# Far tiles of a sparse attention summed in one PSUM bank, far products and clips divided anew between VectorE and GpSimd

## The chip, the cores and the metric

The kernel runs on the 8 cores of one Trainium2 chip, in fp32. Each core computes 256 of the 2,048 tokens; the cores exchange nothing. The time is device microseconds of the slowest core. Each core has TensorE (matmul), VectorE, ScalarE, GpSimd and SyncE (which here only issues DMAs). They run their own instruction queues in order and wait for each other through semaphores.

## What is computed

`xn` is the layer norm of `x` (2,048 tokens, 128 channels). The result is `x + A(xn) + F(xn)`.

```python
# A: attention over fixed offsets, 16 heads of 8 channels, then a GELU FFN
OFFSETS = 0..32 and 48, 64, 96, 128, 192
scores = stack([(q * shift(k, d)).sum(-1) for d in OFFSETS]) * scale + pos_bias   # masked before the start
alpha = softmax(scores)
out = sum(alpha[i] * shift(v, d) for i, d in enumerate(OFFSETS))
x = x + (flat(out) * sigmoid(xn @ gate_w + gate_b)) @ out_w + out_b
A = x + gelu(ln(x) @ fc1_w + fc1_b) @ fc2_w + fc2_b

# F: eight experts, the best two weighted
gate = minimum(g, 7); up = clip(u, -7, 7)            # g, u = flat @ gate_up + bias
act = (up + 1) * gate * sigmoid(1.702 * gate)
F = sum over experts of w[e] * (act[e] @ down[e] + down_bias[e])
```

The offsets 0 to 32 are called near here, the five others far.

## The kernel before

A core holds its 256 tokens as two tiles of 128 (t = 0 and 1) and a halo of 256 tokens before them. Everything is written out by hand: one function for each engine, whose order in the code is the order of the queue, and semaphores named after what is done.

**Near part.** The scores of blocks of 32 queries against windows of 64 keys are matmuls on TensorE into four banks (b = 0 to 3). VectorE takes their maxima (`near_max`), ScalarE the exponentials, VectorE transposes the result (`near_transpose(b)`, L573, semaphore `probt_done`), and TensorE multiplies it by the values (`near_values(b)`, L874, 32 small matmuls for each b) into `O_NEAR`. GpSimd masks the maxima (L322) and TensorE brings them to token order (`maxima_to_tokens`, L861, `ntok_ps`), which VectorE reads as `N_TOK`.

**Far part.** For each token tile there are five shifted rows of keys and values in `kvf`. GpSimd multiplies queries by keys (`far_scores(t)`, L298, 640 elements in each partition), VectorE sums over the 8 channels of a head (`far_score_sum(t)`, L631), takes the maximum over the offsets (`nfar`, L637), joins it with the near maxima (`nall`, L642) and forms the joint differences (`expo`, L643 and L645). ScalarE's exponential of them (L455, `far_exp`) goes into the ninth column of `prod`, and the far values are multiplied by it (`far_values`): eight of the ten products (five offsets, two tiles) on VectorE (L650), two on GpSimd (L304). Tile 0's five products are then added up by TensorE as matmuls with the identity (`far_sum`, L845), in a corner of the bank that also has `N_TOK`; tile 1's by VectorE in a reduction (L663, `ofar`). VectorE scales the near part (L659), adds the far sums (L666, L669), takes the reciprocal of the weights' sum (L672) and writes `o` (L675), which TensorE transposes (L912).

**Experts.** `experts_in(e)` (L823) makes gate and up of expert e on TensorE, ScalarE brings them out (`up` L424, `th` L418), `up` is clipped (on GpSimd for the first POOL_CLIPS experts, L330, on VectorE for the others, L578), VectorE multiplies the two (`times_gate`, L588), GpSimd multiplies by the token's weight (`times_weight`, L312, eight times), TensorE applies `down` (L836). ScalarE loads a new function table ahead of the root of the second layer norm (L462, root at L465).

TensorE's order around the change is `near_values(2)`, `near_values(3)`, `maxima_to_tokens`, `experts_in(3)`, `experts_in(4)`, `open_sum` (L832, the bias rows of the experts' sum), `far_sum`, `experts_in(5)`, `experts_in(6)`, the transpositions of `o`, `experts_in(7)`, the output projection (L920, L923), the experts' `down`.

Of the kernel before, what the change touches and what calls it, by code (L numbers as in the profile page):

```python
# [10 lines left out]
TILES, OWN_TILES = COLS // 128, OWN // 128  # L11
HEADS, HD = 16, 8
# [7 lines left out]
HN = HD + 1  # L20
# [3 lines left out]
NFAR = len(FAR)  # L24
# [9 lines left out]

POOL_CLIPS = 2
CLOSED = -1e30
# [26 lines left out]
def build(nc, x_own, x_halo, xt, first_consts, w_first, w_gate, late_consts, router, gate_up, down, down_bias, fc1, fc2, out_w, out, w_rows):  # L63
# [3 lines left out]
    with ExitStack() as ctx:  # L67
        def sb(name, shape, dt=fp32):
            return ctx.enter_context(nc.sbuf_tensor(name, shape, dt))
# [64 lines left out]
        linv = sb("linv", [128, OWN_TILES, HEADS])  # L134
        ofar = sb("ofar", [128, HEADS, HN])
        o_sum = sb("o_sum", [128, OWN_TILES, HEADS, HN])
# [25 lines left out]
        def bank(b, c0=0, c1=512):  # L162
            return ps[:, 512 * b + c0:512 * b + c1]
# [9 lines left out]
        O_NEAR = bank(B_O, 0, OWN_TILES * HG * VB).rearrange("p (t n) -> p t n", t=OWN_TILES)  # L173
        FAR_SUM = bank(B_NTOK, 64, 64 + HEADS * HN)
        N_TOK = bank(B_NTOK, 0, OWN_TILES * HEADS).rearrange("p (t n) -> p t n", t=OWN_TILES)
# [5 lines left out]
                 "near_exp nmask_done probt_done v_ps v_done far_ps far_ev far_shift far_bias far_prod sfar_sum sfar_done ntok_ps expo_sh expo_done "  # L181
                 "far_exp far_pv far_pv_pool ofar_done far_sum_ps near_part o_add linv_done o_ps o_done o_tr mix_done attn_ps x1_read stats2 sd2_done rs2_done z2_done z2_tr h2_a "
                 "h2_b fc1_ps hid_done fc2_ps outs_ps sum_done y_done w_tr wt_done w_stored wrep_in0 wrep_in1 gu_ps u_done th_done "
# [3 lines left out]
        with nc.Block() as block:  # L187
# [44 lines left out]
            def _(pool):  # L232
                P = nc.gpsimd
# [60 lines left out]
                def far_scores(t):  # L294
                    pool.wait_ge(S["qtok_done"], 1)
                    pool.wait_ge(S["far_ev"], 2)
                    pool.wait_ge(S["far_shift"], 16 * 2 * len(SHIFTS))
                    P.tensor_tensor(heads_prod[:, t], q_tok[:, t, :].rearrange("p (h d) -> p h d", d=HD).unsqueeze(  # L298
                        1).to_broadcast([128, NFAR, HEADS, HD]), kvf[:, 4 * t + 2:4 * t + 2 + NFAR, 0, :].rearrange(
                            "p f (h d) -> p f h d", d=HD), ALU.mult).then_inc(S["far_prod"], 1)  # L300

                def far_values():
                    pool.wait_ge(S["far_exp"], 1)
                    P.tensor_tensor(heads_prod[:, 0, 3:5],  # L304
                                    prod[:, 0, 3:5, :, HD].unsqueeze(3).to_broadcast([128, 2, HEADS, HD]),
                                    kvf[:, 5:7, 1, :].rearrange("p f (h d) -> p f h d", d=HD), ALU.mult
                                    ).then_inc(S["far_pv_pool"], 1)

                def times_weight(e):
# [9 lines left out]
                far_scores(0)  # L319

                pool.wait_ge(S["near_max"], SC_BANKS)
                P.tensor_tensor(nmax_m[:].rearrange("p s g j -> p (s g) j"),  # L322
                                nmax[:].rearrange("p s g -> p (s g)").unsqueeze(2).to_broadcast([128, BLOCKS * HG, J]),
                                cb[:, C_JM:C_JM + J].unsqueeze(1).to_broadcast([128, BLOCKS * HG, J]), ALU.mult
                                ).then_inc(S["nmask_done"], 1)
                far_scores(1)

                for e in range(POOL_CLIPS):
                    pool.wait_ge(S["u_done"], e + 1)
                    P.tensor_scalar(up[:, e, :], up[:, e, :], 1.0 - LIMIT, 1.0 + LIMIT, ALU.max, ALU.min  # L330
                                    ).then_inc(S["u_clip_pool"], 1)
                pool.wait_ge(S["sfar_done"], 1)
                far_values()
                for e in range(EXPERTS):
# [144 lines left out]
            def _(dve):  # L479
# [91 lines left out]
                def near_transpose(b):  # L571
                    dve.wait_ge(S["near_exp"], b + 1)
                    V.transpose(prob_t[:, SC_BLOCKS * b:SC_BLOCKS * b + SC_BLOCKS].rearrange("p s g w -> p (s g w)"),  # L573
                                prob[:, b, :]).then_inc(S["probt_done"], 1)

                def clip(e):
                    dve.wait_ge(S["u_done"], e + 1)
                    V.tensor_scalar(up[:, e, :], up[:, e, :], 1.0 - LIMIT, 1.0 + LIMIT, ALU.max, ALU.min  # L578
                                    ).then_inc(S["u_clip"], 1)
# [53 lines left out]
                far_score_sum(0)  # L633
                near_transpose(3)
                far_score_sum(1)
# [9 lines left out]
                V.tensor_tensor(expo[:, :, NFAR, :], nall[:], N_TOK, ALU.subtract).then_inc(S["expo_sh"], 1)  # L645
                clip(2)
                dve.wait_ge(S["far_exp"], 1)

                def far_values(t, n):
# [4 lines left out]

                far_values(0, 3)
                far_values(1, NFAR)
                dve.wait_ge(S["expo_done"], 1)
# [3 lines left out]
                                ).then_inc(S["near_part"], 1)  # L661
                dve.wait_ge(S["far_pv"], 2)
                V.tensor_reduce(ofar[:], prod[:, 1].rearrange("p f h n -> p h n f"), AX.X, ALU.add).then_inc(S["ofar_done"], 1)  # L663
                dve.wait_ge(S["near_part"], 1)
                dve.wait_ge(S["far_sum_ps"], 1)
                V.tensor_tensor(o_sum[:, 0], o_sum[:, 0], FAR_SUM.rearrange("p (h n) -> p h n", n=HN), ALU.add  # L666
                                ).then_inc(S["o_add"], 1)
                dve.wait_ge(S["ofar_done"], 1)
                V.tensor_tensor(o_sum[:, 1], o_sum[:, 1], ofar[:], ALU.add).then_inc(S["o_add"], 1)  # L669
                clip(3)  # L670
                dve.wait_ge(S["o_add"], 2)
                V.reciprocal(linv[:], o_sum[:, :, :, HD]).then_inc(S["linv_done"], 1)  # L672
# [53 lines left out]
            def _(pe):  # L726
# [111 lines left out]

                def far_sum():

                    pe.wait_ge(S["expo_sh"], 1)
                    pe.wait_ge(S["far_pv"], 1)
                    pe.wait_ge(S["far_pv_pool"], 1)
                    for f in range(NFAR):
                        last = E.matmul(FAR_SUM, ident, prod[:, 0, f].rearrange("p h n -> p (h n)"), start=(f == 0),  # L845
                                        stop=(f == NFAR - 1), skip_group_check=True)
                    last.then_inc(S["far_sum_ps"], 1)
# [52 lines left out]
                near_values(2)  # L900
                near_values(3)
                maxima_to_tokens()
                experts_in(3)
                experts_in(4)
                open_sum()
                far_sum()
                experts_in(5)
                experts_in(6)

                for n, t in enumerate((1, 0)):  # L910
                    pe.wait_ge(S["o_done"], n + 1)
                    last = E.transpose(bank(B_OT, 128 * t, 128 * t + 128), o[:, t, :], ident)  # L912
                last.then_inc(S["o_tr"], 1)
                experts_in(7)
                pe.wait_ge(S["mix_done"], 1)
# [115 lines left out]
```

## Time and profile before

| | us |
|---|---|
| median of 3 runs | 46.29 (46.22 to 47.65) |
| the profiled execution | 46.09 |
| its span, slowest core, first to last instruction | 44.2 |
| spans of the eight cores | 43.7 to 44.2 |

| engine | busy us | share of the span |
|---|---|---|
| TensorE, matmuls | 36.7 | 83% |
| VectorE | 32.5 | 74% |
| ScalarE | 28.4 | 64% |
| GpSimd | 23.0 | 52% |

The busy shares are means over stages with different limits; in the stage of the change, 21 to 33 us, the timeline has to be read. The time that the execution takes beyond its span, 1.9 us here, lies ahead of the first instruction and behind the last.

In the profile PE is TensorE's matmul, PEld its weight load, DVE VectorE, ACT ScalarE, POOL GpSimd. A fp32 matmul shows as two records. Rows of different lines can overlap a little at their ends, since an engine issues its next instruction before the last one's result is written.

### The profile page before, as it was taken

To read this page: it belongs to the slowest core of one execution; us is meant where nothing else is said; L and a number is where in the kernel's file an instruction comes from. 1 tells how busy PE (TensorE), PEld (TensorE's weight loads), DVE (VectorE), ACT (ScalarE), POOL (GpSimd) and SP (SyncE) were. 2 spreads that over 40 slices of the span, in tenths; PEclk is the share of its full clock that TensorE was granted. 3 is DMA by queue.
4 is the path that set the end of the run, shared out by engine and by line. 5 is a ranking of instruction groups with operands and counts; after the bars stand their busy time and mean duration, and the time that the engine had idled before them with its cause. 6 is when DMAs were issued, how large, how long until landed. Compare 5 with 4: busy or idle time off the path is not lost.

```text
span 44.2 us, 1055 instructions; the slowest of 8 cores (43.7 to 44.2 us)
## 1 busy us (share of the span) xinstructions
PE 36.7 (83%) x370; PEld 26.3 (60%) x370; DVE 32.5 (74%) x88; ACT 28.4 (64%) x67; POOL 23.0 (52%) x43
## 2 busy tenths in 40 slices
PE   0999589999996999499999959979988828999800
PEld 0323046788884868099698449837953224889600
DVE  2003995799979799999689699999999998304310
ACT  0940339799599579999930999993991864690000
POOL 5700429975008899899997440007799266500000
PEclk9999999999999999999999999999999999999999
DMA  0399279898829996698314995740000000000021
GB/s 0 55 331 242 52 214 242 161 188 239 348 101 209 260 250 117 145 278 209 125 51 159 282 297 161 104 145 30 9 0 0 0 0 0 7 15 0 0 70 49
DMA packets 3622, 5.69 MB, mean 129 GB/s; under 512 B 528, under 2 KB 2592, under 8 KB 3616
## 3 DMA queue, kind: packets, MB, share of 16 engines
q1 hardware_dynamic: 3328, 5.42, 48.4%
q10 hardware_dynamic: 288, 0.20, 1.5%
q8 instruction: 3, 0.05, 0.7%
q14 instruction: 3, 0.02, 0.3%
HBM read 4.55 MB, written 0.14 MB: 106 GB/s over the span
## 4 chain that ended last, share of the span: by engine, by line
DVE 40%; PE 21%; ACT 14%; issue 8%; DMA 7%; POOL 4%; POOLq 0%; DVEq 0%
DMA xo<-in_x_own 7%; PE ps L937 4%; PE ps L946 4%; ACT vbd L432 4%; ACT prob L411 4%; DVE th L588 3%; DVE prod L650 3%; PE ps L836 3%; DVE kvf L551 2%; ACT prob L402 2%; DVE kbd L545 2%; PE ps L744 2%; DVE z L706 2%; DVE sfar L631 2%; PE ps L823 2%
## 5 line engine op out<-in xcount | busy, mean ns | idle before, releaser
L312 POOL TENSOR_TENSOR act_w<-th,w_rep 128x256 f32<-128x256 f32 x8 | 6.2, 786 | 6.6 <-DVE th L588 6.6
L823 PE MATMUL ps<-xn_t,gu 128*128 128x256 f32 x32 | 8.0, 389 | 0.0
L823 PEld LDWEIGHTS ps<-xn_t,gu 128*128 128x128 f32 x32 | 5.7, 189 | 0.7
L731 PE MATMUL ps<-warm 128*128 128x512 bf16 x12 | 4.5, 536 | 1.2 <-DVE warm L491 1.2
L836 PE MATMUL ps<-act_w,down_sb 128*128 128x256 f32 x16 | 4.7, 399 | 0.3 <-POOL act_w L312 0.2
L787 PE MATMUL ps<-kbd,qm 128*128 128x256 f32 x16 | 3.9, 388 | 0.4 <-ACT ps L357 0.4
L588 DVE SCALAR_TENSOR_TENSOR th<-th,up 128x256 f32<-128x256 f32 x8 | 4.1, 546 | 0.1
L424 ACT ACTIVATE up<-ps,up_bias 128x256 f32<-128x256 f32 x8 | 3.7, 482 | 0.8 <-PE ps L823 0.8
L418 ACT ACTIVATE th<-ps,wa 128x256 f32<-128x256 f32 x8 | 3.7, 494 | 0.0
L836 PEld LDWEIGHTS ps<-act_w,down_sb 128*128 128x128 f32 x16 | 2.7, 189 | 1.7 <-POOL act_w L312 1.5
L731 PEld LDWEIGHTS ps<-warm 128*128 128x128 bf16 x12 | 1.5, 132 | 3.4 <-issue 1.6
L787 PEld LDWEIGHTS ps<-kbd,qm 128*128 128x128 f32 x16 | 2.9, 189 | 1.0 <-ACT qm L386 0.6
L298 POOL TENSOR_TENSOR prod<-q_tok,kvf 128x640 f32<-128x640 f32 x2 | 3.1, 1550 | 0.2 <-DMA kvf<-kvf 0.2
L573 DVE STREAM_TRANSPOSE prob_t<-prob 128x512 f32<-128x512 f32 x4 | 2.8, 694 | 0.4 <-ACT prob L411 0.4
L874 PE MATMUL ps<-vbd,prob_t 128*32 128x36 f32 x128 | 2.3, 200 | 0.7 <-ACT vbd L432 0.7
L874 PEld LDWEIGHTS ps<-vbd,prob_t 128*32 128x32 f32 x128 | 2.0, 112 | 1.3 <-ACT vbd L432 1.0
L562 DVE TENSOR_REDUCE nmax<-ps 128x8 f32<-128x512 f32 x4 | 2.7, 669 | 0.0
L503 DVE BATCH_NORM_STATS2 stats<-xo 128x6 f32<-128x128 f32 x2 | 0.5, 286 | 2.9 <-DMA xo<-in_x_own 2.9
L402 ACT ACTIVATE prob<-prob 128x512 f32<-128x512 f32 x3 | 1.9, 631 | 0.8 <-DVE prob L567 0.7
L473 ACT ACTIVATE hid<-ps,wa 128x256 f32<-128x256 f32 x4 | 1.8, 473 | 0.8 <-PE ps L937 0.8
L357 ACT COPY ps<-ca 128x512 f32<-128x512 f32 x4 | 2.2, 594 | 0.0
L330 POOL TENSOR_SCALAR up<-up 128x256 f32<-128x256 f32 x2 | 2.1, 1066 | 0.2
(137 smaller groups left out, 84.3 us busy)
## 6 DMA issues: line engine op xcount, KB each, us to landing
gu<-in_gate_up SPq DMA_DIRECT2D x2, 512.0 KB, 9.0
w_rep<-w_rows SPq DMA_DIRECT2D x2, 512.0 KB, 5.9
kvf<-kvf SPq DMA_DIRECT2D x3, 192.0 KB, 3.0
down_sb<-in_down SPq DMA_DIRECT2D x1, 512.0 KB, 7.0
fc_sb<-in_fc SPq DMA_DIRECT2D x2, 256.0 KB, 6.6
ca<-in_first_consts SPq DMA_DIRECT2D x1, 256.0 KB, 6.0
wa<-in_w_first SPq DMA_DIRECT2D x1, 211.0 KB, 3.5
cl<-in_late_consts SPq DMA_DIRECT2D x1, 196.0 KB, 6.9
```

The costliest lines, as they stand in the source:

```text
L298: P.tensor_tensor(heads_prod[:, t], q_tok[:, t, :].rearrange("p (h d) -> p h d", d=HD).unsqueeze(1).to_broadcast([128, NFAR, HEADS, HD]), ...
L312: P.tensor_tensor(act_w[:, e, :], th[:, e, :], w_rep[:, e, :], ALU.mult).then_inc(S["act_done"], 1)
L402: A.activation(prob[:, b, :], prob[:, b, :], ACT.Exp).then_inc(S["near_exp"], 1)
L418: A.activation(th[:, e, :], bank(B_GU[e % len(B_GU)], 0, OWN), ACT.Gelu_apprx_sigmoid, bias=col(C_GU + 2 * e)).then_inc(S["th_done"], 1)
L424: A.activation(up[:, e, :], bank(B_GU[e % len(B_GU)], OWN, 2 * OWN), ACT.Identity, bias=up_bias[:, e:e + 1]).then_inc(S["u_done"], 1)
L573: V.transpose(prob_t[:, SC_BLOCKS * b:SC_BLOCKS * b + SC_BLOCKS].rearrange("p s g w -> p (s g w)"), prob[:, b, :]).then_inc(S["probt_done" ...
L588: V.scalar_tensor_tensor(out=th[:, e, :], in0=th[:, e, :], scalar=TOP, in1=up[:, e, :], op0=ALU.min, op1=ALU.mult).then_inc(S["gu_act"], 1)
L731: last = E.matmul(bank(b), warm[:, 0:128], warm[:], start=True, stop=True, skip_group_check=True)
L787: last = E.matmul(sc[b][:, i].rearrange("p g w -> p (g w)"), qm[:, s].rearrange("p j r -> p (j r)"), kbd[:, :, BLOCK * s:BLOCK * s + WINDO ...
L823: last = E.matmul(bank(B_GU[e % len(B_GU)], OWN * half, OWN * half + OWN), gu[:, e, INNER * half:INNER * half + INNER], xn_t[:], start=Tru ...
L836: return E.matmul(bank(B_ACC, 0, OWN), down_sb[:, e, :], act_w[:, e, :], start=False, stop=(e == EXPERTS - 1), skip_group_check=True)
L874: last = E.matmul(O_NEAR[32 * g:32 * g + 32, t, VB * hg:VB * hg + VB], prob_t[:, s, hg, BLOCK * half:BLOCK * half + BLOCK], vbd[:, s + hal ...
```

## The change

Tile 1's five products are added up by TensorE too, beside tile 0's in the same bank; the reduction on VectorE and its buffer `ofar` are gone, and the two additions of far sums become one over both tiles. GpSimd takes three of the ten far products (one of tile 0, two of tile 1) and four clips (experts 0 to 3) in place of two, and makes both far score products in a row, ahead of the masked maxima. VectorE's last near transposition stands behind the joint differences. On TensorE the maxima go ahead of `near_values(3)`, which stands behind `experts_in(3)`, and `experts_in(6)` stands behind the transpositions of `o`.

```diff
-POOL_CLIPS = 2
+POOL_CLIPS = 4
-        FAR_SUM = bank(B_NTOK, 64, 64 + HEADS * HN)
+        FAR_SUM = bank(B_NTOK, 64, 64 + OWN_TILES * HEADS * HN)
...
-                def far_values():
+                def far_values(t, f):
+
                     pool.wait_ge(S["far_exp"], 1)
-                    P.tensor_tensor(heads_prod[:, 0, 3:5],
-                                    prod[:, 0, 3:5, :, HD].unsqueeze(3).to_broadcast([128, 2, HEADS, HD]),
-                                    kvf[:, 5:7, 1, :].rearrange("p f (h d) -> p f h d", d=HD), ALU.mult
-                                    ).then_inc(S["far_pv_pool"], 1)
+                    P.tensor_tensor(heads_prod[:, t, f:NFAR],
+                                    prod[:, t, f:NFAR, :, HD].unsqueeze(3).to_broadcast([128, NFAR - f, HEADS, HD]),
+                                    kvf[:, 4 * t + 2 + f:4 * t + 2 + NFAR, 1, :].rearrange("p f (h d) -> p f h d", d=HD),
+                                    ALU.mult).then_inc(S["far_pv_pool"], 1)
...
                 far_scores(0)
 
+                far_scores(1)
                 pool.wait_ge(S["near_max"], SC_BANKS)
...
-                far_scores(1)
-
-                for e in range(POOL_CLIPS):
+
+                def clip(e):
...
-                pool.wait_ge(S["sfar_done"], 1)
-                far_values()
+                clip(0)
+                far_values(0, 4)
+                far_values(1, 3)
+                for e in range(1, POOL_CLIPS):
+                    clip(e)
                 for e in range(EXPERTS):
                     times_weight(e)
...
                 far_score_sum(0)
-                near_transpose(3)
                 far_score_sum(1)
...
-                clip(2)
+                near_transpose(3)
                 dve.wait_ge(S["far_exp"], 1)
...
-                far_values(0, 3)
-                far_values(1, NFAR)
+                far_values(0, 4)
+                far_values(1, 3)
...
-                dve.wait_ge(S["far_pv"], 2)
-                V.tensor_reduce(ofar[:], prod[:, 1].rearrange("p f h n -> p h n f"), AX.X, ALU.add).then_inc(S["ofar_done"], 1)
                 dve.wait_ge(S["near_part"], 1)
-                dve.wait_ge(S["far_sum_ps"], 1)
-                V.tensor_tensor(o_sum[:, 0], o_sum[:, 0], FAR_SUM.rearrange("p (h n) -> p h n", n=HN), ALU.add
+                dve.wait_ge(S["far_sum_ps"], OWN_TILES)
+                V.tensor_tensor(o_sum[:], o_sum[:], FAR_SUM.rearrange("p (t h n) -> p t h n", t=OWN_TILES, n=HN), ALU.add
                                 ).then_inc(S["o_add"], 1)
-                dve.wait_ge(S["ofar_done"], 1)
-                V.tensor_tensor(o_sum[:, 1], o_sum[:, 1], ofar[:], ALU.add).then_inc(S["o_add"], 1)
-                clip(3)
-                dve.wait_ge(S["o_add"], 2)
+                dve.wait_ge(S["o_add"], 1)
...
-                def far_sum():
+                def far_sum(t):
 
                     pe.wait_ge(S["expo_sh"], 1)
-                    pe.wait_ge(S["far_pv"], 1)
-                    pe.wait_ge(S["far_pv_pool"], 1)
+                    pe.wait_ge(S["far_pv"], t + 1)
+                    pe.wait_ge(S["far_pv_pool"], t + 1)
+                    w = HEADS * HN
                     for f in range(NFAR):
-                        last = E.matmul(FAR_SUM, ident, prod[:, 0, f].rearrange("p h n -> p (h n)"), start=(f == 0),
-                                        stop=(f == NFAR - 1), skip_group_check=True)
+                        last = E.matmul(FAR_SUM[:, w * t:w * t + w], ident, prod[:, t, f].rearrange("p h n -> p (h n)"),
+                                        start=(t == 0 and f == 0), stop=(f == NFAR - 1), skip_group_check=True)
                     last.then_inc(S["far_sum_ps"], 1)
...
                 near_values(2)
-                near_values(3)
                 maxima_to_tokens()
                 experts_in(3)
+                near_values(3)
                 experts_in(4)
                 open_sum()
-                far_sum()
+                far_sum(0)
+                far_sum(1)
                 experts_in(5)
-                experts_in(6)
 
                 for n, t in enumerate((1, 0)):
...
                 last.then_inc(S["o_tr"], 1)
+                experts_in(6)
                 experts_in(7)
```

What VectorE's queue holds from the first far score sum to `o`, before (`prob_t` is the near transposition, `up` a clip, `prod` the far values, `ofar` the reduction):

```order
L631 TENSOR_REDUCE sfar<-prod 128x80
L573 STREAM_TRANSPOSE prob_t<-prob 128x512
L631 TENSOR_REDUCE sfar<-prod 128x80
L637 TENSOR_REDUCE nfar<-sfar 128x32
L642 TENSOR_TENSOR nall<-ps,nfar 128x32
L643 TENSOR_TENSOR expo<-sfar,nall 128x2x80
L645 TENSOR_TENSOR expo<-nall,ps 128x2x16
L578 TENSOR_SCALAR up<-up 128x256
L650 TENSOR_TENSOR prod<-prod,kvf 128x48x8
L650 TENSOR_TENSOR prod<-prod,kvf 128x80x8
L659 TENSOR_TENSOR o_sum<-ps,expo 128x288
L663 TENSOR_REDUCE ofar<-prod 128x144
```

The same place in VectorE's queue of the changed kernel, up to the one addition of far sums (its line numbers are a few higher):

```order
L635 TENSOR_REDUCE sfar<-prod 128x80 x2
L640 TENSOR_REDUCE nfar<-sfar 128x32
L645 TENSOR_TENSOR nall<-ps,nfar 128x32
L646 TENSOR_TENSOR expo<-sfar,nall 128x2x80
L648 TENSOR_TENSOR expo<-nall,ps 128x2x16
L577 STREAM_TRANSPOSE prob_t<-prob 128x512
L653 TENSOR_TENSOR prod<-prod,kvf 128x64x8
L653 TENSOR_TENSOR prod<-prod,kvf 128x48x8
L662 TENSOR_TENSOR o_sum<-ps,expo 128x288
L667 TENSOR_TENSOR o_sum<-o_sum,ps 128x288
```

The transposition has moved from between the two score sums to behind the differences, where a clip stood; the reduction and a second clip are no longer there.

TensorE's queue of the changed kernel from the third near block to the transpositions of `o` (near blocks write `ps` from `vbd,prob_t`, experts from `xn_t,gu`, maxima from `nmax_m,cl`, far additions from `prod,xo`):

```order
L873 MATMUL ps<-vbd,prob_t 32x36 x16
L860 MATMUL ps<-nmax_m,cl 32x16 x8
L821 MATMUL ps<-xn_t,gu 128x256 x2
L873 MATMUL ps<-vbd,prob_t 32x36 x16
L821 MATMUL ps<-xn_t,gu 128x256 x2
L830 MATMUL ps<-w_t,db 128x256
L844 MATMUL ps<-prod,xo 128x144 x10
L821 MATMUL ps<-xn_t,gu 128x256 x2
L911 MATMUL ps<-xo,o 128x128 x2
```

And before:

```order
L874 MATMUL ps<-vbd,prob_t 32x36 x32
L861 MATMUL ps<-nmax_m,cl 32x16 x8
L823 MATMUL ps<-xn_t,gu 128x256 x4
L832 MATMUL ps<-w_t,db 128x256
L845 MATMUL ps<-prod,xo 128x144 x5
L823 MATMUL ps<-xn_t,gu 128x256 x4
L912 MATMUL ps<-xo,o 128x128 x2
```

The fourth near block has moved behind an expert, with its wait for the last transposition; there are ten far additions in place of five, and one expert in place of two stands between them and the transpositions of `o`.

## Rows read from the trace of the kernel before

**Rows 1.** Spans and clock: the core, its span, mean granted clock of TensorE

```profile
core 2: 44.2 us, clock 1.000
...
core 4: 44.2 us, clock 1.000
```

**Rows 2.** Chain that ended last, core 4: start us, length us, what

```profile
28.23 0.30 DVE o_sum L666
...
29.24 0.30 DVE o L675
...
33.21 0.34 DVE x L690
```

**Rows 3.** Timeline, core 4, VectorE: start, length, instruction, count, [idle before it, releaser]

```profile
21.43 0.71 DVE L573 STREAM_TRANSPOSE prob_t<-prob 128x512 f32<-128x512 f32 x1 [0.44 <-ACT prob L411]
22.25 0.90 DVE L631 TENSOR_REDUCE sfar<-prod 128x80 f32<-128x720 f32 x1
23.19 0.43 DVE L637 TENSOR_REDUCE nfar<-sfar 128x32 f32<-128x160 f32 x1
...
23.88 0.33 DVE L643 TENSOR_TENSOR expo<-sfar,nall 128x160 f32<-128x160 f32 x1
...
24.86 1.77 DVE L650 TENSOR_TENSOR prod<-prod,kvf 128x384 f32<-128x384 f32 x2 [0.35 <-ACT prod L455]
26.55 0.44 DVE L659 TENSOR_TENSOR o_sum<-ps,expo 128x288 f32<-128x288 f32 x1
26.92 1.39 DVE L663 TENSOR_REDUCE ofar<-prod 128x144 f32<-128x720 f32 x1
...
28.86 0.35 DVE L672 RECIPROCAL linv<-o_sum 128x32 f32<-128x32 f32 x1
...
29.66 0.75 DVE L588 SCALAR_TENSOR_TENSOR th<-th,up 128x256 f32<-128x256 f32 x2
...
31.06 2.15 DVE L588 SCALAR_TENSOR_TENSOR th<-th,up 128x256 f32<-128x256 f32 x3
```

**Rows 4.** Timeline, core 4, TensorE (two records for each large matmul)

```profile
21.82 1.04 PE L874 MATMUL ps<-vbd,prob_t 128*32 128x36 f32 x58
...
22.78 0.28 PE L861 MATMUL ps<-nmax_m,cl 128*32 128x16 f32 x10
23.00 2.00 PE L823 MATMUL ps<-xn_t,gu 128*128 128x256 f32 x8
24.92 0.69 PE L832 MATMUL ps<-w_t,db 8*128 8x256 f32 x2
26.09 1.46 PE L845 MATMUL ps<-prod,xo 128*128 128x144 f32 x10 [0.48 <-POOL prod L304]
27.40 1.89 PE L823 MATMUL ps<-xn_t,gu 128*128 128x256 f32 x8
...
30.86 0.71 PE L920 MATMUL ps<-outw,mix_t 128*128 128x128 f32 x4
```

**Rows 5.** Timeline, core 4, GpSimd

```profile
19.83 0.41 POOL L322 TENSOR_TENSOR nmax_m<-nmax,wa 128x128 f32<-128x128 f32 x1
20.19 1.54 POOL L298 TENSOR_TENSOR prod<-q_tok,kvf 128x640 f32<-128x640 f32 x1
21.84 2.21 POOL L330 TENSOR_SCALAR up<-up 128x256 f32<-128x256 f32 x2
24.97 0.98 POOL L304 TENSOR_TENSOR prod<-prod,kvf 128x256 f32<-128x256 f32 x1 [0.93 <-ACT prod L455]
```

**Rows 6.** Timeline, core 4, ScalarE, table load and root

```profile
31.89 1.28 ACT L462 ACT_TABLE_LOAD   x1
...
34.38 0.20 ACT L465 ACTIVATE sd<-mv 128x2 f32<-128x2 f32 x1 [0.99 <-DVE mv L697]
```

**Rows 7.** Timeline, core 2, TensorE, inside the third near block

```profile
22.41 0.91 PE L874 MATMUL ps<-vbd,prob_t 128*32 128x36 f32 x50 [0.50 <-issue]
```

**Rows 8.** Waits, core 2, VectorE: who for whom, us in total, times, longest

```profile
DVE nall L642 <- PE ps L861: 0.4, 1, 0.4
```

More of the change, by code:

```diff
@@ L134, in build @@
         linv = sb("linv", [128, OWN_TILES, HEADS])
-        ofar = sb("ofar", [128, HEADS, HN])
         o_sum = sb("o_sum", [128, OWN_TILES, HEADS, HN])
@@ L181, in build @@
                  "near_exp nmask_done probt_done v_ps v_done far_ps far_ev far_shift far_bias far_prod sfar_sum sfar_done ntok_ps expo_sh expo_done "
-                 "far_exp far_pv far_pv_pool ofar_done far_sum_ps near_part o_add linv_done o_ps o_done o_tr mix_done attn_ps x1_read stats2 sd2_done rs2_done z2_done z2_tr h2_a "
+                 "far_exp far_pv far_pv_pool far_sum_ps near_part o_add linv_done o_ps o_done o_tr mix_done attn_ps x1_read stats2 sd2_done rs2_done z2_done z2_tr h2_a "
                  "h2_b fc1_ps hid_done fc2_ps outs_ps sum_done y_done w_tr wt_done w_stored wrep_in0 wrep_in1 gu_ps u_done th_done "
```

## The prediction

> **What bounds the kernel now.** I first read the spans of the cores: the slowest, cores 2 and 4, both have 44.2 us at full granted clock [rows 1], so no stray core and no throttle sets the time. Then the chain that ended last: it goes through the addition of the far sum on VectorE at 28.23, the normalized attention output `o` at 29.24 and the residual sum `x1` at 33.21 [rows 2] (on VectorE's own timeline `x1` starts some 0.1 earlier, since instructions overlap at their ends). The timeline of VectorE shows why: from the exponents (24.86) on it has hardly a gap. It makes eight of the ten far products (1.77 us), scales the near part, adds up tile 1's far values in a reduction of 1.39 us, and then goes to the reciprocal and to `o` [rows 3]. TensorE meanwhile stands still before tile 0's five additions (0.48 us, for GpSimd's product) [rows 4]. So the limit from 24.8 to 33.2 is VectorE; TensorE has a little slack, and that slack is what the change spends.
>
> I count the kernel's path in three joints: (a) the exponents, (b) `o`, (c) from `o` to the end. Behind `o` the order on VectorE is the same before and after: `o`, two gate products, mix, a clip, three gate products, `x1`. A shift of `o` therefore goes to the end of the kernel one for one, if nobody else is late there (looked at below).
>
> **Part 1: the exponents come earlier.** GpSimd makes the second score product directly behind the first. The mask product that stood between them began at 19.83 and held the second product back to 20.19 [rows 5]; that one now ends at 21.73 - 0.36 = 21.37. VectorE no longer puts a transposition in front of the second score sum, so the sum starts at 21.41 in place of 22.25. Sum to joint maximum 0.94, maximum to differences 0.69 [rows 3]: the differences start at 23.05, if TensorE has delivered the maxima to tokens. TensorE does them behind one near block now, not two: 64 near matmuls took from 21.82 to about 22.76, so half is 0.47; with the maxima (0.2) it is through at 22.5 and the result usable some 0.35 later, 22.85 [rows 4]. The two arrive together. Gain at this joint: 0.8 us. ScalarE's exponential follows it (24.0 for 24.83).
>
> **Part 2: the last transposition.** It waits behind the differences: start 23.05 + 0.33 = 23.4, length 0.71, end 24.1; before, it ended at 22.14 [rows 3]. VectorE pays nothing for it, since it would wait for the exponential there anyway. Who waits for it is TensorE: the last near block stands behind the fourth expert and ahead of the fifth. TensorE starts expert 3 at 22.6 and is done at 23.55 (two experts took 23.00 to 24.92, so 0.96 each [rows 4]). Then it stands until 24.15, with everything queued behind: near block 0.47 and 0.12 of changeover, expert 4 0.96, the opening of the sum 0.55 (its 0.69 less the tail). The first far addition can thus start at 24.15 + 0.59 + 0.96 + 0.55 = 26.25, where it was free to start at 25.5 and did at 26.09.
>
> **Part 3: ten additions on TensorE.** Five took from 26.09 to 27.40 up to the next group, 1.31, each of the ten records 0.12 apart, and their result came 0.16 behind that [rows 4]. Ten additions: 1.31 + 1.22 = 2.53. End: 26.25 + 2.53 + 0.16 = 28.95.
>
> **Part 4: the products.** VectorE does 512 and 384 elements per partition, GpSimd 128 and 256. Before, VectorE did 1,024 in 1.77 and GpSimd 256 in 0.98 at the same time [rows 3, 5]. At those rates VectorE needs 1.55 and GpSimd 1.5 (0.98, and for 128 elements the mask product's 0.41 to half of 0.98). Bounds: 1.5 if they overlap, 2.1 if they only alternate. From 24.05 that is ready at 25.6 to 26.15; tile 0 is needed at 26.25, tile 1 at 27.5. So this edit costs nothing; the cover is TensorE's lateness, and without it the bound would be 26.15.
>
> **Part 5: VectorE's additions and clips.** Gone: the reduction (1.39), one of two additions, two clips. The new sum of 288 elements with one operand in PSUM is not in the trace by itself; the near part has that form, 0.44 long and 0.37 to the next start [rows 3]. Bounds 0.30 (the half-sized addition [rows 2]) and 0.44; I take 0.37, the nearest row's spacing. Reciprocal to `o` was 0.38 (28.86 to 29.24 [rows 2, 3]). But VectorE has nothing to do from about 26.1 until 28.95: the time freed there is idle time. `o` starts at 28.98 + 0.37 + 0.38 = 29.73, against 29.24: **0.5 us later**. The moved clips cost GpSimd 1.1 each [rows 5]: from 26.1 to 29.4, in its idle stretch before the weights' products; their readers come after 30.
>
> **Behind `o`.** TensorE now has two experts behind the transpositions, not one: the attention matmuls move from 30.86 to 30.86 + 0.5 + 0.9 = 32.3 and are through 0.7 later, 33.0; `x1` is due at 33.13 + 0.5 = 33.6, so it hides by 0.6. ScalarE's last gate value comes 0.9 + 0.5 later, so its table load starts at 33.3 (31.89 before) and it is free at 34.8; the root it must then take is due at 34.38 + 0.5 = 34.9 [rows 6]. Hidden by 0.1 only: the tightest cover.
>
> **Other cores.** Core 2 is as slow as core 4 [rows 1], but by another road: in its near block TensorE stops for 0.50 us with nothing to wait for (22.41 [rows 7]), and VectorE waits 0.4 for the maxima [rows 8]. That pause stands a few matmuls into the third near block, in TensorE's order ahead of everything that is moved, so I expect it again. The 50 matmuls behind it took until about 23.15, so the 25 or so left of the block end at 22.8, the maxima at 23.0, usable at 23.3: 0.45 later than on core 4. Before, that was half hidden under the transposition and the second score sum; now the differences, the transposition, the late near block and all additions hang on it one behind the other. Such a core loses 0.5 + 0.45 = 0.95.
>
> **The sum.** Core 4: the last far addition on VectorE started at 28.23, now at 28.98, +0.75 (first addition on TensorE +0.16, five more +1.22; against that -0.63, since the finished far sum no longer waits, as it did from 27.55 to 28.23, for VectorE's reduction). From there to `o` it was 1.01, now 0.37 + 0.38 = 0.75, -0.26. Together +0.5; on a core with the pause +0.95. Span 44.2 + 0.95 = 45.15. The profiled execution took 46.09, the median is 46.29, 0.2 above it: 46.29 + 0.95 = 47.24, stated as 47.2.
>
> **A rule of the Trainium skill against the trace.** First the rows: two gate products took 0.75 us (29.66) and three took 2.15 (31.06), while GpSimd was multiplying. But during the second clip of GpSimd (until 24.05) the differences on VectorE, begun at 23.88, took no more than their usual 0.33 [rows 3, 5]. The page "SBUF — State Buffer", section "Who interferes with whom", says that a VectorE instruction with two SBUF inputs and a GpSimd instruction that reads SBUF exclude each other for the whole instruction, clips included. By that the three clips until 29.4 would stop `o` if it came before them; as it comes at 29.7, the rule gives the same 47.2. It bites only in the third rival.
>
> **Rivals.** (1) *The pause does not matter*: it is absent on all cores, or hidden. Then the slowest core loses what core 4 does, 0.5: 46.8. TensorE's queue may also be tighter than I took it: two experts behind one another took 1.89 less the 0.16 tail, 0.87 each [rows 4], and the opening could take half of 0.87; the first addition then starts at 26.05, and the loss is 0.3: 46.6. For it: core 4 is without the pause; against: core 2. (2) *ScalarE's table loads become the end*: their cover is 0.1. If experts 6 and 7 are through 0.4 later than reckoned, the root and all behind it come 0.3 later still: 47.5. Against: no queue ahead of them is longer than counted. (3) *Faster*: TensorE is not late. If its additions could start when the products allow (tile 0 at 25.0, tile 1 at 26.15), they end at 26.15 + 1.31 + 0.16 = 27.6 and `o` starts at 28.4, 0.85 earlier: 45.4. That takes an earlier transposition: each 0.1 that the first addition starts before 26.25 gives 0.1 back, and at 25.75 the kernel is as fast as before. The differences cannot start before the second score product is there, 21.37, so I see no such 0.5. And there the clips (26.1 to 29.4) would lie over `o`; if they exclude it, up to 1.0 is lost again.
>
> **Numbers.** Pause and late additions 0.55 (47.2, own range 46.9 to 47.4); rival 1 0.3; rival 2 0.1; rival 3 0.05. Range for eight in ten: 46.5 to 47.5, which takes in rival 1's tighter queue and rival 2. Two per cent, about what a measurement of this kernel can tell from no change, is 0.93 us, the line is at 47.22: the main case sits on it. I split it, 0.3 above and 0.25 below; rival 2 is above, rival 1 below, of rival 3 a fifth (with the clips in the way) below. Slower 0.4, same 0.56, faster 0.04.
>
> **What would show it.** Right: exponential near 24.0 on core 4; an idle stretch of TensorE ahead of the last near block, released by the transposition; the twenty far records from 26.2 to 28.9 without a gap; VectorE idle for 2.5 us or more, released by TensorE; `o` at 29.7, on core 2 near 30.2; `x1` 3.9 behind `o` as before. Wrong: TensorE waiting for far products, the far sum ready before 28.4, a score difference later than 23.4 without a pause on that core, or ScalarE's root waiting for its table.

## The result and the profile after

| | before | changed |
|---|---|---|
| median, us | 46.36 (46.22 to 47.65, 4 runs) | 47.47 (47.30 to 48.72, 4 runs) |
| ratio | | 1.024 (95%: 1.018 to 1.030) |
| profiled execution, us | 46.09 | 47.38 |
| spans of the cores, us | 43.7 to 44.2 | 44.7 to 45.6 |

The changed kernel is slower, by 1.1 us in the medians; the interval leaves open whether by more than 2%. Some executions of any of these kernels take over 1.5% longer than its fastest, and the ratios leave such slow runs out, the medians do not.

The first two lines of the changed kernel's page: its span, then busy time, share of the span and instructions of each engine.

```profile
span 45.6 us, 1074 instructions; the slowest of 8 cores (44.7 to 45.6 us)
...
PE 38.6 (85%) x380; PEld 27.9 (61%) x380; DVE 30.4 (67%) x84; ACT 28.6 (63%) x67; POOL 26.0 (57%) x46
```

VectorE is 2.1 us less busy than before (32.5), TensorE 1.9 and GpSimd 3.0 more. The work went where it was sent, and the kernel became slower. The chain that ended last, core 6 (start, length, what), says why:

```profile
23.84 0.63 DVE prob_t L577
...
24.52 0.71 PE ps L873 x32
25.23 1.06 PE ps L821 x4
26.29 0.62 PE ps L830 x2
26.92 2.66 PE ps L844 x20
...
29.67 0.47 DVE o_sum L667
```

From the late transposition to the one addition, the end goes through TensorE's queue: near block, expert, opening, ten additions. Before, it was VectorE's row from 24.86 to 28.86 [rows 2, 3]. VectorE's timeline of the same core (start, length, instruction, count, [idle before it, releaser]):

```profile
23.42 0.33 DVE L646 TENSOR_TENSOR expo<-sfar,nall 128x160 f32<-128x160 f32 x1
...
23.76 0.70 DVE L577 STREAM_TRANSPOSE prob_t<-prob 128x512 f32<-128x512 f32 x1
24.40 1.39 DVE L653 TENSOR_TENSOR prod<-prod,kvf 128x512 f32<-128x512 f32 x2
25.72 0.44 DVE L662 TENSOR_TENSOR o_sum<-ps,expo 128x288 f32<-128x288 f32 x1
29.67 0.46 DVE L667 TENSOR_TENSOR o_sum<-o_sum,ps 128x288 f32<-128x288 f32 x1 [3.51 <-PE ps L844]
30.16 0.35 DVE L670 RECIPROCAL linv<-o_sum 128x32 f32<-128x32 f32 x1
30.55 0.49 DVE L673 TENSOR_TENSOR o<-o_sum,linv 128x128 f32<-128x128 f32 x2
...
34.45 0.41 DVE L688 TENSOR_TENSOR x<-ps,xn_b 128x256 f32<-128x256 f32 x1
```

The whole gain stands in one bracket: VectorE is through with its part at 26.16 and waits 3.51 us for TensorE. On TensorE's timeline the same stretch has no hole but one, 0.42 ahead of the last near block, which waits for the transposition:

```profile
24.52 0.71 PE L873 MATMUL ps<-vbd,prob_t 128*32 128x36 f32 x32 [0.42 <-DVE prob_t L577]
25.16 1.13 PE L821 MATMUL ps<-xn_t,gu 128*128 128x256 f32 x4
26.22 0.69 PE L830 MATMUL ps<-w_t,db 8*128 8x256 f32 x2
26.85 2.72 PE L844 MATMUL ps<-prod,xo 128*128 128x144 f32 x20
29.40 1.03 PE L821 MATMUL ps<-xn_t,gu 128*128 128x256 f32 x4
```

GpSimd's timeline, same core, with the far score products, the three far products and the last three clips:

```profile
18.58 3.05 POOL L297 TENSOR_TENSOR prod<-q_tok,kvf 128x640 f32<-128x640 f32 x2
...
24.45 1.88 POOL L304 TENSOR_TENSOR prod<-prod,kvf 128x128 f32<-128x128 f32 x2 [1.14 <-ACT prod L459]
26.41 3.34 POOL L330 TENSOR_SCALAR up<-up 128x256 f32<-128x256 f32 x3
```

**A common zero.** The cores do not start alike: GpSimd's first far score product begins between 17.80 and 18.58 on the eight cores, and before between 17.77 and 18.31, on core 4 at

```profile
18.31 1.56 POOL L298 TENSOR_TENSOR prod<-q_tok,kvf 128x640 f32<-128x640 f32 x1 [0.20 <-DMA kvf<-kvf]
```

Everything in dispute lies behind it. So from here on I give distances from its start, as the middle of the cores on which TensorE's pause of [rows 7] is absent; from core to core they repeat within some 0.15. (In single executions of the experiments one core starts as late as 20.33; its span grows by that, and the distances do not.) By them `o` moved from 10.93 (29.24 - 18.31) to 11.97 (30.55 - 18.58), by 1.04, and the kernel's end from 25.9 to 26.9. That is the 1.1 of the medians but for the scatter of the starts.

### The profile page after: what moved, and what is told of

Its sections match the earlier page's. It is cut to its first block, busy times and chain, and to the rows that moved or that the text cites. A ratio compares the mean times of both kernels' runs of the same rounds, so it can differ in the third digit from the quotient of the medians.

```text
span 45.6 us, 1074 instructions; the slowest of 8 cores (44.7 to 45.6 us)
## 1 busy us (share of the span) xinstructions
PE 38.6 (85%) x380; PEld 27.9 (61%) x380; DVE 30.4 (67%) x84; ACT 28.6 (63%) x67; POOL 26.0 (57%) x46
## 4 chain that ended last, share of the span: by engine, by line
PE 33%; DVE 28%; POOL 16%; DMA 8%; issue 7%; ACT 2%; POOLq 0%; DVEq 0%
DMA xo<-in_x_own 8%; POOL prod L297 7%; PE ps L844 6%; PE ps L937 4%; PE ps L821 4%; PE ps L946 4%; PE ps L834 3%; DVE kvf L555 2%; DVE kbd L549 2%; DVE z L704 2%; PE ps L742 2%; DVE sfar L635 2%; PE ps L756 2%; DVE qm L541 2%; PE ps L873 2%
## 5 line engine op out<-in xcount | busy, mean ns | idle before, releaser
L729 PE MATMUL ps<-warm 128*128 128x512 bf16 x12 | 5.4, 607 | 1.2 <-DVE warm L495 1.2
L330 POOL TENSOR_SCALAR up<-up 128x256 f32<-128x256 f32 x4 | 4.3, 1064 | 0.5 <-ACT up L428 0.2
L667 DVE TENSOR_TENSOR o_sum<-o_sum,ps 128x288 f32<-128x288 f32 x1 | 0.5, 455 | 3.5 <-PE ps L844 3.5
L844 PE MATMUL ps<-prod,xo 128*128 128x144 f32 x20 | 2.7, 291 | 0.0
L844 PEld LDWEIGHTS ps<-prod,xo 128*128 128x128 f32 x20 | 2.5, 190 | 0.3 <-issue 0.3
```

The source lines that it names most:

```text
L729: last = E.matmul(bank(b), warm[:, 0:128], warm[:], start=True, stop=True, skip_group_check=True)
L844: last = E.matmul(FAR_SUM[:, w * t:w * t + w], ident, prod[:, t, f].rearrange("p h n -> p (h n)"), start=(t == 0 and f == 0), stop=(f == N ...
```

## The experiments

The expectations speak of four theories. A: the end hangs on TensorE's queue behind the late transposition. B: VectorE's load is still the limit. C: the two experts behind the transpositions of `o` hold up the end. D: GpSimd's clips stop VectorE.

The middle columns are such distances in us.

| kernel | first far addition | `o` | end | ratio to before (95%) |
|---|---|---|---|---|
| before | 7.79 | 10.93 | 25.9 | |
| changed | 8.27 | 11.97 | 26.9 | 1.024 (1.018 to 1.030) |
| transposition early | 7.79 | 11.49 | 26.4 | 1.013 (1.001 to 1.024) |
| reduction back | 8.28 | 10.82 | 25.8 | 0.994 (0.985 to 1.003) |
| clips back | 8.28 | 12.06 | 26.9 | 1.031 (1.015 to 1.048) |
| near block late | 7.58 | 11.28 | 26.2 | none |
| mixed | 6.92 | 10.07 | 25.3 | 0.987 (0.980 to 0.995) |
| mixed, clips back | 6.99 | 10.43 | 25.4 | 0.993 (0.988 to 0.998) |
| far part alone | 7.70 | 11.45 | 26.4 | 1.008 (1.004 to 1.011) |
| mixed, clip first | 7.13 | 10.28 | 25.2 | 0.990 (0.983 to 0.996) |
| expert 6 early | 8.27 | 11.97 | 26.9 | 1.026 (1.017 to 1.036) |

**The transposition back between the score sums** (all else as changed).

```diff
                 far_score_sum(0)
+                near_transpose(3)
                 far_score_sum(1)
...
-                near_transpose(3)
```

> The changed kernel with VectorE's last near transposition back between the two far score sums; all else as changed. Theory A (TensorE's late queue sets `o`: the wait for the transposition, 0.8 us, and the five more additions): the joint differences and the exponentials come 0.65 later, but TensorE's fourth near block no longer waits, its first far addition starts some 0.65 earlier, the far products (ready about 26.8) still in time for tile 1, `o` 0.6 earlier, time 46.85, ratio to before 1.012. Rival B (what counts is how early the exponentials come, and VectorE is the limit): 0.65 later all through, 48.1.

Timeline of core 4, VectorE:

```profile
21.44 0.71 DVE L577 STREAM_TRANSPOSE prob_t<-prob 128x512 f32<-128x512 f32 x1 [0.45 <-ACT prob L415]
...
28.80 0.45 DVE L667 TENSOR_TENSOR o_sum<-o_sum,ps 128x288 f32<-128x288 f32 x1 [2.41 <-PE ps L844]
```

and TensorE:

```profile
23.65 0.71 PE L873 MATMUL ps<-vbd,prob_t 128*32 128x36 f32 x32
...
25.98 2.72 PE L844 MATMUL ps<-prod,xo 128*128 128x144 f32 x20
```

The exponents come 0.64 later than in the changed kernel (`nall` at 5.25 for 4.61), the near block waits for nothing, the first addition starts 0.48 earlier, and `o` 0.48 earlier. Later exponents and an earlier end: of the exponents' gain nothing reaches `o`, while what TensorE's queue loses or gains arrives whole. This is A, and B cannot do it. The step is shorter than the 0.65 and 0.6 expected.

**Tile 1 added up by VectorE again, on the changed order.**

```diff
+                dve.wait_ge(S["far_pv"], 2)
+                dve.wait_ge(S["far_pv_pool"], 2)
+                V.tensor_reduce(ofar[:], prod[:, 1].rearrange("p f h n -> p h n f"), AX.X, ALU.add).then_inc(S["ofar_done"], 1)
...
-                far_sum(1)
```

(and the two additions of `far_sum(0)` and `ofar` in place of the one).

> The changed kernel with tile 1 added up by VectorE's reduction again, TensorE adding tile 0 alone (five additions, not ten); products, clips and orders as changed. Theory A: TensorE's result comes 1.2 earlier, at about 28.05 of a core like core 4, the reduction lies in VectorE's idle stretch (26.2 to 27.6), `o` about 1.2 earlier, time 46.25, ratio 0.998. Rival B (VectorE's load is the limit): the reduction's 1.39 is added, 48.5. Rival C (the two experts behind the transpositions of `o` set the end): no change, 47.4.

VectorE's timeline, core 4 (its first score product starts at 18.72):

```profile
26.52 1.41 DVE L668 TENSOR_REDUCE ofar<-prod 128x144 f32<-128x720 f32 x1 [0.27 <-POOL prod L305]
28.54 0.30 DVE L671 TENSOR_TENSOR o_sum<-o_sum,ps 128x144 f32<-128x144 f32 x1 [0.61 <-PE ps L850]
```

`o` comes 1.15 earlier, with 1.4 us more work on VectorE: the reduction lies wholly in the time in which VectorE waits for TensorE, and there is still 0.61 of waiting behind it. It is TensorE's queue that sets `o` in this kernel too, now with five additions in place of ten; five take 1.22 to 1.31 [rows 4].

**Two clips back on VectorE.**

```diff
-POOL_CLIPS = 4
+POOL_CLIPS = 2
...
                 near_transpose(3)
+                clip(2)
...
+                clip(3)
                 dve.wait_ge(S["o_add"], 1)
```

> The changed kernel with the clips of experts 2 and 3 on VectorE again, in their old places (behind the transposition, and between the far sums' addition and the reciprocal); GpSimd clips two. Theory A: VectorE has idle time there, so no change, 47.4 to 47.5; `o` at the same distance from the far sums (the reciprocal waits 0.49 for the addition in any case). Rival D (GpSimd's longer queue of products and clips keeps VectorE from the shared SBUF port, as the Trainium skill's page on SBUF would have it for any GpSimd instruction that reads SBUF): 0.3 to 0.6 faster.

`o` moves by 0.09, and the end does not move: the clips are a side matter in this order, as A has it. The ratio's interval is wide, so that this rests on the distances. One core shows something else, the pause that the prediction counted on. TensorE's timeline, core 5:

```profile
23.23 0.55 PE L875 MATMUL ps<-vbd,prob_t 128*32 128x36 f32 x23 [0.67 <-issue]
```

VectorE's, same core:

```profile
24.07 0.19 DVE L645 TENSOR_TENSOR nall<-ps,nfar 128x32 f32<-128x32 f32 x1 [0.96 <-PE ps L862]
...
25.43 1.87 DVE L654 TENSOR_TENSOR prod<-prod,kvf 128x512 f32<-128x512 f32 x2
...
31.49 0.49 DVE L675 TENSOR_TENSOR o<-o_sum,linv 128x128 f32<-128x128 f32 x2
```

and GpSimd's:

```profile
25.32 1.57 POOL L304 TENSOR_TENSOR prod<-prod,kvf 128x128 f32<-128x128 f32 x2 [1.99 <-ACT prod L459]
```

There `nall` is 0.86 later than on the other cores, `o` 0.84 (31.49 - 18.59 = 12.90) and the end 0.86. The far products (25.32 and 25.43) are taken up in part 4 below.

**The last near block behind expert 4.**

```diff
                 experts_in(3)
-                near_values(3)
                 experts_in(4)
+                near_values(3)
```

> The changed kernel with TensorE's last near block behind expert 4 in place of ahead of it: one line moved. Theory A: expert 4 fills the 0.8 us in which TensorE stood, the block finds its transposition ready, the first far addition starts 0.6 to 0.7 earlier (tile 1's products are ready at 26.1, before they are needed), time 46.85, ratio 1.01. If TensorE's wait was not on the path: 47.4.

TensorE's timeline, core 6 (first score product at 18.02):

```profile
24.35 0.71 PE L873 MATMUL ps<-vbd,prob_t 128*32 128x36 f32 x32
24.99 0.69 PE L830 MATMUL ps<-w_t,db 8*128 8x256 f32 x2
25.62 2.72 PE L844 MATMUL ps<-prod,xo 128*128 128x144 f32 x20
```

The hole ahead of the near block is gone, `o` comes 0.69 earlier. Four cores of this execution have the pause, with `nall` 0.37 to 0.66 late and `o` 0.38 to 0.67; its slowest core, 3, has it and also started at 19.01. Of the four times three are 47.37 to 47.85 and one is 46.65 (46.85 expected). That gives no ratio, so what this edit shows rests on the distances of the four undisturbed cores.

**Both, and the far additions ahead of the opening.** The two orders' gains should add up if both lie in one queue: 1.15 + 0.69 = 1.84.

```diff
                 experts_in(4)
+                near_values(3)
+                far_sum(0)
                 open_sum()
-                far_sum(0)
-                far_sum(1)
```

(with the reduction back as above).

> Meant to beat both kernels: the changed kernel with tile 1's sum on VectorE again (as in e2), TensorE's last near block behind expert 4 (as in e4) and the opening of the experts' sum behind the far additions. Theory A: TensorE's five additions are through at about 27.2 of a core like core 4 and are no longer waited for; the limit is the far products (7.7 us behind the start of the first far score product on GpSimd), then the reduction, the additions and the reciprocal, 2.25. From that start to `o` 9.95 to 10.1 us, against 10.93 before, 11.94 in the changed kernel and 10.82 in e2. Time 45.5, ratio 0.98. Rule of exclusion between GpSimd's clips and VectorE's two-input instructions (Trainium skill, page on SBUF): the clips now lie over the additions and over `o`, each stretched by up to 1.0; then the distance is 10.7 or more and the time 46.1 or more.

> e5 with the clips of experts 2 and 3 on VectorE again, one behind the transposition, one between the far additions and the reciprocal. GpSimd then clips once over this stretch, ending ahead of `o`. If GpSimd's clips exclude VectorE, this is 0.3 to 0.8 us faster than e5. If they don't, it is the same or up to 0.3 slower, since the clip behind the transposition stands ahead of the far products, which now bound the time.

VectorE's timeline in the first of the two, core 4 (first score product at 18.25):

```profile
26.05 1.39 DVE L668 TENSOR_REDUCE ofar<-prod 128x144 f32<-128x720 f32 x1 [0.27 <-POOL prod L305]
27.36 0.29 DVE L671 TENSOR_TENSOR o_sum<-o_sum,ps 128x144 f32<-128x144 f32 x1
...
28.30 0.69 DVE L679 TENSOR_TENSOR o<-o_sum,linv 128x128 f32<-128x128 f32 x2
28.91 0.74 DVE L593 SCALAR_TENSOR_TENSOR th<-th,up 128x256 f32<-128x256 f32 x2
```

and GpSimd's, the last three clips:

```profile
26.03 3.47 POOL L331 TENSOR_SCALAR up<-up 128x256 f32<-128x256 f32 x3
```

`o` is 1.90 earlier than in the changed kernel and 0.86 earlier than before; now nothing waits for TensorE between the reduction and `o`. Both kernels beat before, by 1.3% and 0.7%: the intervals lie below 1, the gains below 2%. That 1.90 is close to the 1.84 added up proves little: the opening was moved as well, and the limit has passed from TensorE's queue to the far products and the reduction behind them. Only here does D show. `o` takes 0.69 in place of 0.49, and from `o` to the end it is 15.2, in place of 14.9 in all others. With two clips on VectorE it is 14.9 again, `o` is 0.36 later, and the end hardly differs (25.4 for 25.3): what GpSimd's clips take from `o`'s followers, VectorE's take ahead of `o`.

**A clip ahead of GpSimd's products**, to get the third one away from `o`.

```diff
                 clip(0)
+                clip(1)
                 far_values(0, 4)
                 far_values(1, 3)
-                for e in range(1, POOL_CLIPS):
+                for e in range(2, POOL_CLIPS):
```

> e5 with GpSimd's second clip ahead of its far products (in the 1.2 us in which it waits for the exponential) in place of behind them, so that its last clip ends ahead of `o`. In e5 the second half of `o`, begun 0.19 us behind the start of a clip, took 0.48 in place of 0.28, and the way from `o` to the end was 15.18 in place of 14.91. Theory A with this small exclusion: `o` stays at 10.05 to 10.1 behind the first far score product, the way to the end is 14.91 again, time 0.2 to 0.25 below e5, ratio 0.982. If the 0.27 has another cause: same as e5, 0.987.

VectorE's differences on core 5, and GpSimd's two clips ahead of its products:

```profile
22.98 0.54 DVE L648 TENSOR_TENSOR expo<-sfar,nall 128x160 f32<-128x160 f32 x1
```

```profile
21.80 2.21 POOL L331 TENSOR_SCALAR up<-up 128x256 f32<-128x256 f32 x2 [0.24 <-ACT up L430]
```

`o` to end is 14.9 again, as expected, but `o` is 0.1 to 0.25 later than in the mixed kernel, where no change was expected. The clip only moved its toll: its second one now begins just ahead of the differences, and these take 0.54 in place of the 0.33 of the changed kernel, with the exponential and all products behind them. The one pays the other: end 25.2 for 25.3, and the intervals of the two ratios overlap almost wholly. I can't tell these two apart. (Core 4 is left out here: it started at 20.33, its TensorE stood idle for 1.70 us and then had a granted clock of 0.66 from 24 to 26 us and of 0.50, the lower level of 1.2 GHz, from 26 to 28, and `o` came at 10.79.)

**The far part alone on the kernel before:** ten additions on TensorE, GpSimd's three products and the one addition, with the old orders and the old clips.

> The kernel before with only the far part changed: ten additions on TensorE, GpSimd three of ten products; all orders, the transposition and the clips as before. Theory A: TensorE's first addition starts where it did (7.8 us behind the start of the first far score product), the twenty records end 2.73 later, handed over 0.1 later: VectorE's addition at 10.65, `o` at 11.5 against 10.93 before: +0.55, time 46.9, ratio 1.012. Rival B (VectorE's load is the limit, its reduction is saved): 0.4 to 0.9 faster than before.

TensorE's timeline, core 4 (first score product at 18.00):

```profile
25.73 2.70 PE L842 MATMUL ps<-prod,xo 128*128 128x144 f32 x20
```

and VectorE's:

```profile
28.54 0.45 DVE L664 TENSOR_TENSOR o_sum<-o_sum,ps 128x288 f32<-128x288 f32 x1 [2.17 <-PE ps L842]
```

`o` is 0.52 later than before. So the 1.04 splits in half: 0.52 are the far part, that is the five more additions net of the reduction saved, and 0.52 the new orders, in which the late transposition alone is 0.48. In the changed order the ten additions cost more (1.15 against the kernel with the reduction back), since there TensorE's queue sets `o` with five additions as with ten, and five more cost nearly their length; before, VectorE set it, and they were partly hidden.

**Expert 6 ahead of the transpositions again.**

> The changed kernel with expert 6 ahead of the transpositions of `o` again. Theory A: the far sums are through before, so this move was no part of the loss; TensorE reaches the transpositions some 0.2 us after `o` is there, the mix product 0 to 0.2 later, time 47.4 to 47.6, ratio 1.02 to 1.03. Rival C (two experts behind the transpositions set the end through the attention matmuls or ScalarE's table load): 0.3 to 0.8 faster.

`o` and end stay at 11.97 and 26.9: C falls. ScalarE's timeline, core 4 of this kernel, table load and root:

```profile
32.96 1.28 ACT L466 ACT_TABLE_LOAD   x1
...
35.38 0.20 ACT L469 ACTIVATE sd<-mv 128x2 f32<-128x2 f32 x1 [0.93 <-DVE mv L695]
```

The same of the changed kernel, core 6, with the small instruction (`scratch`) that brings the load about:

```profile
34.06 1.28 ACT L466 ACT_TABLE_LOAD   x1
35.35 0.20 ACT L466 ACTIVATE scratch<-warm 128x1 f32<-128x1 bf16 x1
35.70 0.20 ACT L469 ACTIVATE sd<-mv 128x2 f32<-128x2 f32 x1
```

The cover is 35.70 - 35.55 = 0.15 in the one and 0.93 in the other, and neither is short.

**The changed kernel once more**, for the pause.

> The changed kernel once more, unaltered, to see which cores have TensorE's pause inside the third near block in another execution: a pause that belongs to the place of a core on the chip would be on cores 2 and 6 again (it was in the kernel before); one that comes by chance moves. A core that has it should reach `o` 0.3 to 0.9 us later than the others, counted from its first far score product (11.95 without).

47.41 us; no core has the pause, `o` is 11.92 to 12.12 on all eight. So neither of the two cases expected came, and this run says nothing of the pause's price.

## Why it came out so

I forecast 47.2 and it took 47.47 (47.38 in the profiled execution): inside the range, and by 0.03. How close that is to 47.2 is luck: the sum of 0.95 came from two terms, of which the first was half of what it should have been (0.5 for 1.04) and the second (0.45, the pause) did not happen. What was right is the path: TensorE's queue behind the late transposition, and ten additions in it.

**Part 1, exponents: right.** Differences at 4.84, forecast 4.74 (23.05 - 18.31); the exponential's start went from 6.03 to 5.30, 0.73 earlier, forecast 0.8.

**Part 2, the transposition holds TensorE: right in mechanism, short in size.** In distances, forecast and measured: end of the transposition 5.79, 5.88; start of expert 4 6.43, 6.58; first far addition 7.94, 8.27. A third of a microsecond came from small things, each read from a row that stood elsewhere: the expert took 1.06 where I had 0.96 (half of a row with two experts, in which the second starts with no wait or change behind it), the opening 0.63 where I had 0.55, block and changeover 0.64 for 0.59, and the differences were 0.10 late.

**Part 3, ten additions: right.** 2.72 for 2.69 with the tail. They ran without a gap, and no product was late.

**Part 4, products cost nothing: right.** They were ready at 7.75 (26.33), ahead of TensorE at 8.27; within my bounds, near the upper one. While GpSimd made its 384 elements in 1.88, VectorE's 896 took 1.39; with the clips back, core 5, GpSimd started 0.11 us ahead of VectorE and took 1.57, and VectorE 1.87. So each engine needs 0.3 to 0.5 less where it starts first, while both together are done after 1.93 and 1.98; neither was measured alone. The Trainium skill, "SBUF — State Buffer", "Who interferes with whom", says that such multiplications of two SBUF inputs exclude each other; these rows agree with that.

**Part 5, additions and clips: the term that was mis-sized.** I priced the new sum at its nearest row's spacing, 0.37, and the handover from TensorE at 0.03. Measured: 0.10 from the last addition's end to the start, 0.49 from there to the reciprocal (29.67 to 30.16). The 0.37 was the distance to an instruction that did not need the result; the reciprocal needs it and waits the full 0.46. Together 0.19. VectorE's idle stretch (3.5 us, forecast over 2.5) and `x1` 3.90 behind `o` came as said.

So core 4's loss, forecast +0.5, is +1.04 (0.49 + 0.55), on every core: 0.35 of the error of 0.55 up to the end of the additions and 0.20 behind it.

**Other cores: the step that failed.** I wrote that the pause "stands a few matmuls into the third near block, in TensorE's order ahead of everything that is moved, so I expect it again", worth 0.45. It is on none of the 16 cores of the two executions of the changed kernel. It was on cores 2 and 6 before, on core 1 with the transposition early, 0 and 3 with the reduction back, 5 with the clips back, 2 with expert 6 early, 4 in the far part alone, on four cores with the near block late, and on none in the three mixed kernels. What I said of its price held: it goes through in full (0.84 of 0.86).

The place was right, and that it must come was not. In all eleven kernels it stands behind the eighth of the third near block's 32 records (these are 16 matmuls in each block, not 32 as stated ahead). The traces also hold, on each core, three packets of 16,384 bytes in DMA queue q8, of the kind "instruction". In the 96 pairs of core and execution, the first of these ended 0.7 to 1.4 us ahead of that eighth record in all 12 cases with a pause (the two records start 0.30 to 0.87 apart). It ended more than 1.4 ahead in 76 others, and there they are 0.02 to 0.03 apart; the 8 left lie between, with 1.2 to 1.4 and 0.03 to 0.19. On core 2 before, for instance, it landed at 20.88 and the records start at 21.71 and 22.41. In the changed kernel it happened to end at least 1.2 ahead on every core. So the pause goes with a late load of instructions, most likely TensorE's own; that is read from all the traces, and no run varied it.

**Rivals.** (1) Its condition came true and its time, 46.8, did not: the slowest core lost twice what I had for core 4. (2) ScalarE's cover was 0.15, forecast 0.1, and held. (3) Its condition, each 0.1 of an earlier first addition gives 0.1 of `o`, is what the experiments bore out (0.48 and 0.48, 0.69 and 0.69). Its line, 7.44 (25.75), was drawn for the short sum: going by the far part alone, `o` would be as early as before with the first addition at 7.70 - 0.52 = 7.2.

## What to carry to other kernels

- Before giving an engine's work away, look at what it will wait for then. VectorE gave up 2.1 us and waited 3.5 for an in-order queue that had got longer and started later; the better kernels gave part of the work back, put independent work of that queue (expert 4) into its wait, and other such work (the opening) behind the additions.
- Moving a producer later is only free if its consumer's place in the other engine's queue moves too: the transposition cost VectorE nothing and `o` 0.48.
- A step before its consumer costs its full length, one before a stranger its spacing, and a tail behind a wait is longer than the same group in a run. A stall seen in one execution goes into the range and not into the sum, until other executions or what landed ahead of it say when it comes.

## What the runs showed of the hardware

- *A GpSimd clip holds VectorE up in its first part only.* In the mixed kernel, on all eight cores, the second half of `o` (two SBUF inputs) starts 0.2 behind the start of the third clip and takes 0.48 in place of 0.28, the clip 1.19 in place of 1.06. The first gate product, also with two SBUF inputs, starts 0.6 into the same clip (28.91 in the rows above; the clip ends at 29.50) and is no longer than usual: two take 0.74. With the clip first, differences that start 0.04 into a clip take 0.54, and those 0.13 into it 0.45; in the kernel before they start 0.8 to 0.9 into one and take 0.33. By the Trainium skill, "SBUF — State Buffer", "Who interferes with whom", the whole clip would have shut the gate product out until 29.50. For this clip with its one input the measurement decides against that; for the multiplications it agrees. The prediction's rival put up to 1.0 us on it; it was 0.3 (15.2 for 14.9 behind `o`).
- *TensorE's pause* of 0.1 to 0.7 us of idle time at one place inside a run of small matmuls, on 0 to 4 of 8 cores in one execution, other cores each time, where a 16 KB instruction packet landed late; what follows is late by up to 0.9 (in the far part alone by 0.05, with the clips back by 0.86).
